# V projections moved behind the fourth Q and K piece, and a planner that counts the stacking copies as one queue

### What is the reference?

```python
h = group_norm(x, gn_weight, gn_bias)
qkv = jnp.einsum('bchw,oc->bohw', h, qkv_weight) + qkv_bias[None, :, None, None]
q, k, v = qkv.reshape(B, 3, NUM_HEADS, hd, H * W)[:, 0..2]
attn = jnp.einsum('bncd,bncf->bndf', q, k) * hd ** (-0.5)
attn = jax.nn.softmax(attn, axis=-1)
out = jnp.einsum('bndf,bncf->bncd', attn, v)
x = x + proj(out)          # block 3 adds the normalized image instead
```

### Which lines change?

The order of the pieces is another one, and with it the buffer that each piece is given; the V projections come after the fourth piece instead of after the eighth. In the planner's table the three copies of a piece hold a new engine, "stacker", for 5.0 us, instead of "dma" for 3.3 us; since only "dma" and "lag" are never busy, the planner now serves the copies one piece after another. No instruction is added or removed.

```diff
 HOLDS = {
     "direct": [("pe", 1.64), ("act", 0.8)], "direct_lo": [("dve", 0.83)], "qk": [("pe", 1.64)], "hi": [("act", 0.8)],
-    "lo": [("dve", 0.83)], "stack": [("dma", 3.3)], "v": [("pe", 1.64), ("act", 0.8)], "max": [("pe", 0.41), ("dve", 1.37)],
+    "lo": [("dve", 0.83)], "stack": [("stacker", 5.0)], "v": [("pe", 1.64), ("act", 0.8)], "max": [("pe", 0.41), ("dve", 1.37)],
...
 PIECE_ORDER_1 = [(0, 0), (1, 0), (1, 1), (0, 1)]
-PIECE_ORDER = [(1, 0), (1, 1), (0, 0), (2, 1), (0, 1), (3, 1), (2, 0), (3, 0), "v", "v", "v", "v"]
+PIECE_ORDER = [(1, 0), (1, 1), (0, 0), (0, 1), "v", "v", "v", "v", (3, 0), (3, 1), (2, 0), (2, 1)]
```

### What did one profiled run look like?

One profiled execution on the slowest core, in us unless ns is written; L12 is line 12 of the kernel. 1 busy time (PEld: TensorE's weight loads), 2 busy tenths in 40 slices (PEclk: granted clock), 3 DMA queues, 4 the chain that ended last, 5 costly groups with the idle time before them and its releaser, 6 DMA issues.

```text
span 445.7 us, 6097 instructions; the slowest of 8 cores (442.6 to 445.7 us)
## 1 busy us (share of the span) xinstructions
PE 396.2 (89%) x2377; PEld 220.9 (50%) x2377; DVE 291.2 (65%) x340; ACT 207.9 (47%) x368; POOL 170.1 (38%) x83
## 2 busy tenths in 40 slices
PE   1989989979459999999999998909999999999897
PEld 1655467744137655555434554306755455533454
DVE  4002356783128888888797775307878897889774
ACT  0412634403103853777675731311665387767560
POOL 1100001221000757399492651000277279764660
PEclk9978999999759999999999999968999999999999
DMA  7700000003999900000000000999950000000002
GB/s 213 224 1 0 0 1 1 1 0 55 126 132 131 125 1 2 1 0 1 1 1 1 0 1 1 117 127 128 127 67 2 1 0 1 0 1 0 2 24 72
DMA packets 10989, 18.88 MB, mean 42 GB/s; under 512 B 1233, under 2 KB 3281, under 8 KB 10962
## 3 DMA queue, kind: packets, MB, share of 16 engines
q1 hardware_dynamic: 10962, 18.51, 27.7%
HBM read 4.87 MB, written 1.05 MB: 13 GB/s over the span
## 4 chain that ended last, share of the span: by engine, by line
PE 65%; DVE 14%; DMA 9%; POOL 4%; ACT 4%; issue 3%; SPq 2%; DVEq 0%; ACTq 0%; POOLq 0%
PE psum L1011 15%; PE psum L1040 13%; PE psum L868 12%; PE psum L1057 9%; DVE acc_dve L542 9%; PE psum L1071 5%; DMA Q<-products 4%; DMA Q<-wqk_sb 4%; POOL acc_pool L542 2%; PE psum L1054 2%; PE psum L1022 2%; SPq L583 1%; DMA cols_sb<-in_cols 1%; PE psum L912 1%; DVE stats L739 1%
## 5 line engine op out<-in xcount | busy, mean ns | idle before, releaser
L823 DVE TENSOR_REDUCE negmax<-psum 128x1 f32<-128x1024 f32 x136 | 161.2, 1219 | 43.7 <-PE psum L1011 43.4
L707 ACT ACTIVATE prob<-psum 128x512 f32<-128x512 f32 x272 | 146.3, 600 | 67.5 <-PE psum L1040 56.9
L542 POOL TENSOR_TENSOR acc_pool<-prob 128x1024 f32<-128x1024 f32 (+2 forms) x16 | 40.8, 2548 | 214.9 <-ACT prob L707 152.3
L1011 PE MATMUL psum<-K,Q 96*128 96x512 f32 x272 | 94.5, 432 | 21.8 <-DMA Q<-wqk_sb 21.5
L1040 PE MATMUL psum<-Q,K 100*128 100x256 f32 (+1 forms) x416 | 104.2, 344 | 5.9 <-ACT prob L707 3.9
L542 POOL TENSOR_TENSOR acc_pool<-acc_pool,prob 128x1024 f32<-128x1024 f32 (+2 forms) x34 | 103.8, 3054 | 4.9
L1040 PEld LDWEIGHTS psum<-Q,K 100*128 100x128 f32 x416 | 65.7, 188 | 63.9 <-issue 45.4
L1057 PE MATMUL psum<-prob,vT 128*32 128x256 f32 (+1 forms) x768 | 74.8, 461 | 0.0
L1011 PEld LDWEIGHTS psum<-K,Q 96*128 96x128 f32 x272 | 45.6, 192 | 46.2 <-issue 35.2
L542 DVE TENSOR_TENSOR acc_dve<-acc_dve,prob 128x256 f32<-128x256 f32 (+2 forms) x28 | 42.2, 1508 | 3.4 <-DVE acc_dve L542 0.5
L868 PE MATMUL psum<-normed,wqkv_sb 128*128 128x512 f32 x64 | 32.7, 670 | 0.6 <-ACT normed L638 0.6
(11 more groups left out here) (120 smaller groups left out, 292.5 us busy)
## 6 DMA issues: line engine op xcount, KB each, us to landing
K<-hi SPq DMA_DIRECT2D x12, 256.0 KB, 9.4
Q<-wqk_sb SPq DMA_DIRECT2D x12, 256.0 KB, 17.5
K<-lo SPq DMA_DIRECT2D x6, 256.0 KB, 11.5
Q<-products SPq DMA_DIRECT2D x6, 256.0 KB, 18.5
K<-products SPq DMA_DIRECT2D x6, 256.0 KB, 21.0
image<-in_x SPq DMA_DIRECT2D x4, 256.0 KB, 4.8
Q<-hi SPq DMA_DIRECT2D x4, 256.0 KB, 20.4
wqkv_sb<-in_wqkv2T SPq DMA_DIRECT2D x1, 768.0 KB, 8.1
```

Source lines behind the costliest of these rows:

```text
L542: engine.tensor_tensor(total, so_far, this, ALU.add).then_inc(summed[by], 1)
L707: act.activation(slot_of(layer, g, s)[:, at:at + width], bank(e)[:, 0:width], ACT.Exp, scale=1.0 if layer == 1 else SCALE).then_inc(taken( ...
L823: dve.tensor_reduce(negmax[group_number(e) % len(negmax)][:, at:at + 1], psum[:, two:two + 2, :].rearrange("p a n -> p (a n)"), AX_X, ALU. ...
L1011: ins = pe.matmul(psum[:, two + i, :], Q[0:SPLIT, h, q], K[0:SPLIT, h, chunk(i)], start=True, stop=True)
```

### How fast was the old version?

| what | value |
|---|---|
| time, median of 2 runs | 447.54 us (447.29 to 447.78) |
| the profiled execution | 447.51 us, span of its slowest core 445.7 us |
| PE busy | 396.2 us (89%) |
| DVE busy | 291.2 us (65%) |
| ACT busy | 207.9 us (47%) |
| POOL busy | 170.1 us (38%) |
| hardware DMA queue | 18.51 MB, 27.7% of 16 engines |

### Did it help?

New time over old: 1.0117, so slower.

The changed kernel takes 453.33 us (median of 7 runs, 452.82 to 453.62) against 448.06 us for the kernel before (6 runs, 447.29 to 448.73): ratio 1.0117, 95% interval 1.0105 to 1.0129. It is slower by about 5.3 us, where about 5.7 us less were forecast. Executions in which some cores stood at a mean clock of 0.80 to 0.93 took some per cent longer, whatever the kernel (489.63 us in one of five of experiment 3), and are not compared here. The profiled execution's slowest core is again core 3, with a span of 450.9 us after 445.7 us.

The account below looks back on a forecast made before the run. The stacking copies were taken to bound the head of each eight-head layer. Projections moved into the wait would save 2.1 to 3.6 us a layer, about 5.7 us in two, giving 441.8 us, range 437.0 to 446.5 us.

Parts of the forecast that it names:

- the third copy bounds the head of the layer, and its landing stays: Head of each eight-head layer: the first row maximum waits for the third stacking copy, which still lands at 300.08 us.
- puts all twelve projections into the wait for the third copy: Before the first maximum: twelve projections of about 1.9 us fill TensorE's wait from 276.4 to about 299.5 us.
- the forecast 2.1 to 3.6 us: Gain per eight-head layer: maxima and subtractions done at 311.8 to 313.3 us, against 315.38 us before.
- the first two matmuls: Right after the third copy lands: the first matmuls, ahead of the first maximum, counted at 0.7 us.
- TensorE is then idle between maxima instead: Among the eight maxima: TensorE's idle time moves there from the wait for the third copy; no cost given.
- an earlier start should be kept to the end of the layer: Behind the maxima: TensorE is busy 29.42 of 30 us, so the 2.1 to 3.6 us a layer stay gained.
- The strongest counter-case: Head of layer: late projection or subtraction awaiting the fourth copy precedes maxima, later groups shuffled less well; 1.5 us lost per layer, 450.5 us.

Follow-up runs that it names:

- experiment 3: Two idle-time matmuls added ahead of each of the last four of the eight maxima in both layers, against the changed kernel: 450.31 us, ratio 1.0048.

### Why was the prediction wrong?

**The main cause.** The change left the last of the eight row maxima at the head of each eight-head layer with too little for TensorE to do, so its granted clock fell from 1.00 (2.4 GHz) to 0.50 (1.2 GHz) there and the first scores ran at it; and it did not bring all projections of the layer ahead of the maxima, so that the eighth maximum ended later. The first costs about 3.2 us in the two layers and the later eighth maximum about 1.9 us, together 5.1 of the 5.3 us by which 453.33 us exceeds 448.06 us. Shown for the clock: two matmuls (bf16, 128x512) added ahead of each of the last four maxima, pure extra work, made the changed kernel faster, 450.31 us, with the clock at 1.00. Shown for the projections: with all twelve ahead of the maxima (the planner's copies at 6.9 instead of 5.0 us) the eighth maximum ended 3.9 and 3.2 us earlier than in the changed kernel, and the time was 446.28 us.

**Right but for 0.6 us: the third copy bounds the head of the layer, and its landing stays.** VectorE started the first maximum 25.96 us after the start of the normalization in layer 2 (25.84 before) and 26.24 us in layer 3 (25.76 before), as means of the cores. These 0.6 us are a part of the 1.9 us; what the trace shows of them is told at the end.

**Wrong, first: that the plan, with the copies counted as one queue, puts all twelve projections into the wait for the third copy.** It put nine there. The wait for the copy shrank from 10.79 to 7.72 us in layer 3 on the slowest core, and three projections and four subtractions stood between the maxima. The prediction looked at how the planner costs the copies and forgot to ask how the planner costs the V projections. The table gives a V projection 1.64 us on TensorE and 0.8 us on ScalarE, and the list of dependences lets each wait for the ScalarE copy of the one before: 2.74 us each with two hand-overs of 0.15 us, where the trace has 8.09 us for four. The planner's own times for layer 3 (start, end, step; us from the layer's first projection; "v" is a V projection, "qk" one of Q or K, "max" here the first maximum):

```
   6.56    9.15 ('v', 3, 0)
...
  14.78   17.37 ('v', 3, 3)
  17.52   19.16 ('qk', 3, 3, 0)
  19.16   21.09 ('max', 3, 0, 0, 0)
  19.57   21.21 ('qk', 3, 3, 1)
```

It believes that TensorE gets to the tenth projection only when the maxima are ready, and so places a maximum first. On an in-order engine that place is a wait: TensorE had finished the ninth projection at 295.83 us and stood until 303.55 us with three projections behind the maximum. With the V entry cut to its 1.64 us on TensorE the same planner lists all twelve ahead of the first maximum; that plan was not run. With the copies costed at 6.9 instead of 5.0 us all twelve came first, and the eighth maximum ended 2.7 and 2.4 us earlier than in the kernel before, inside the forecast 2.1 to 3.6 us. One small term of that forecast was misread: the first two matmuls were put at 0.7 us, where they take 1.19 us in the kernel before and after, at the clock of 0.50 that they find after the wait.

**Wrong, second: "TensorE is then idle between maxima instead", as if that were free, so that "an earlier start should be kept to the end of the layer".** The prediction saw the idle time and gave it no price. With all twelve projections ahead and the eighth maximum about 2.5 us early, the way from it to the first products with V took 9.43 and 8.93 us instead of 7.24 and 7.21, with a mean clock by core of 0.50 to 0.60 through the maxima and of 0.60 to 0.76 from the first scores to the first products; of about 5 us of lead 1.8 us were left at the end. With idle-time matmuls added ahead of the wait and of each maximum the clock held in layer 2 on all cores and the way took 7.18 us; in layer 3 it held on four, and these had spans of 437.5 to 437.8 us, against 442.6 to 445.7 us before. The time, that of the slowest core, was 444.79 us, as on the four others the clock still fell in layer 3, to a mean of 0.58 to 0.75 in the first scores.

In the kernel before, the V projections among the maxima looked like work in the way. They also kept TensorE busy between the last maxima (1.9 us each), and the first scores met a clock of 1.00 on all eight cores in both layers. The page "TensorE: Matmul & The Clock Gate" of the Trainium skill, section "A second HAM failure mode: psum-queue depth-cycling", tells of a kernel in which frequent short idles between groups of matmuls made the clock swing between half and full. The trace agrees: in layer 3 of the changed kernel idles of 0.40 to 1.00 us stand before the last maxima, where TensorE waits for VectorE, and the clock is at 0.50 right after.

**The strongest counter-case named the wrong price.** It had a late projection, or a subtraction that waits on the fourth copy, ahead of the maxima and about 1.5 us a layer, 450.5 us. Late projections and subtractions did come among the maxima, though none of them waited on that copy, and the eighth maximum ended 1.18 and 0.75 us later. The clock, the larger part, was not among the rivals.

**The two halves of the change.** The planner's new table with the old order of the pieces cost 0.68% (451.12 us), though its eighth maximum ended earlier than before: the first scores met a low clock on four of eight cores in layer 2 and on all in layer 3. The new order with the planner's old table cost 1.46% (454.65 us), by late projections, with a clock of 1.00 in the first scores. Both together cost 1.17%, less than the two add up to.

### What carries over to other kernels?

When work is moved out of a stage that another engine paces, ask what TensorE still has to do there: if its share falls well below full, look up the granted clock of the stretch and of the work right behind it, and price that work at the lower clock. A kernel that is planned ahead on in-order engines executes the planner's mistakes as waits: read how the planner costs every kind of step that is moved, not only the one whose cost was mended. With eight cores the time is that of the core on which the clock falls, so look at all of them.

### What did the runs show of the hardware that was not expected?

- The same instructions with the same idle spells kept the clock on one core and lost it on another: with the planner's new table and the old order of the pieces TensorE idled 0.79, 0.40 and 0.49 us around the last maxima of layer 2 on cores 3 and 7; core 3 then had the scores at 1.00, core 7 at 0.50. The spans of that execution went from 444.1 to 449.6 us. What decides it on a given core was not settled.
- PE's busy time grew from 396.2 to 403.8 us with no instruction added. The matmul records get longer as the clock falls (the two of a maximum from 0.73 to 1.22 us), so a busier TensorE can be a slower one.
- In layer 3 of the changed kernel the first maximum came 25.67 to 26.71 us after the start of the normalization by core, where the kernel before had 25.63 to 25.86 us: on five cores the same three copies landed 0.5 to 0.9 us later. On just these five the trace has a load of 16 KB of instructions among the copies, 6.1 or 14.4 us after that start; on the other three it came at 2.5 to 2.8 us, before the first copy, and in the kernel before it came there or after the third copy. No run moved such a load, so that it is the cause is not shown. In layer 2 one core was late by 1.0 us: its layer began at a clock of 0.50, and its first copy was issued at 4.75 instead of 3.62 us.
